# Cross-attention on one core: probabilities transposed by DMA instead of TensorE, values kept as two fp16 halves

## The edit

The transposes leave TensorE. A unit's two fp16 halves lie side by side in one padded buffer of 128 x 3,840, and one DMA transpose, issued on the sync queue, writes all 30 blocks to SBUF in fp16; there is no PSUM tile and no ScalarE copy for it any more. The values are stored once in float32, scaled by a power-of-range factor for each batch and key/value group, and split in `attend` by GpSimd into fp16 halves; the product with them now has 256 columns (one head) and fp16 on both sides. The scores use three PSUM halves of two banks in rotation. The high half of the probabilities moves from VectorE to ScalarE; the row shift and the row factor (with a power of -1 for the reciprocal) move from VectorE to GpSimd. The loops over units are unrolled, value products come six units behind the scores, and three instead of six pieces of Wo are split early.

```diff
-EARLY = 6
+EARLY = 3
...
+def load_value_part(eng, sh, k, v_scr, b, g):
+    chunks = slice(3 * k, min(3 * k + 3, CHUNKS - 1))
+    eng.dma_start(sh.v_raw()[:, chunks], v_scr[b, g, chunks].rearrange("c p n -> p c n")).then_inc(sh.v_ld[k], 16)
...
@@ project: the largest absolute value of each batch and group, in place of the values' low half
-                                nc.vector.tensor_tensor(v_out(s)[:, :, LO, :], op[:, s, :].rearrange("p (g d) -> p g d", g=KVH),
-                                                        v_out(s)[:, :, HI, :].bitcast(F32), ALU.subtract).then_inc(o_lo, 1)
+                                chunk = blocks[k][3] + i - KVH
+                                nc.vector.tensor_reduce(vmax[:, bass.ds(b, 1), chunk, :], op[:, s, :].rearrange("p (g d) -> p g d", g=KVH), AX.X, ALU.max,
+                                                        apply_absolute_value=True).then_inc(o_lo, 1)
...
@@ attend: buffers
-        ph = sb("probs_hi", [P, 2, UNITS, KCOLS], F16)
-        pl = sb("probs_lo", [P, 2, UNITS, KCOLS], F16)
-        PT = 5
-        pt = sb("probs_t", [P, PT, 2, 512], F32R)
+        PF, PR, HB, SLOTS = 3, 4, 3, 3
+        pf = sb("probs", [P, PF, KCOLS], F32)
+        pp = sb("probs_split", [P, PR, 2, PAD], F16)
+        pt = sb("probs_t", [P, HB, 2, CHUNKS, ROWS], F16)
+        v16 = sb("values_split", [P, 2, 2, CHUNKS, D], F16)
...
-        sc = stack.enter_context(nc.psum_tensor("scores", [P, 4, 512], F32))
-        TB, LAG = 3, 3
-        tb = stack.enter_context(nc.psum_tensor("probs_t_psum", [P, TB, 1024], F16))
-        oacc = stack.enter_context(nc.psum_tensor("out_acc", [P, 512], F32))
+        sc = stack.enter_context(nc.psum_tensor("scores", [P, SLOTS, HALF], F32))
+        oacc = stack.enter_context(nc.psum_tensor("out_acc", [P, 2, 512], F32))
...
+        SLOT_PV = 6
+        SLOT_LO = 2
+        SLOT_T = 3
...
@@ GpSimd
+            def split_values(j, k):
...
+                nc.gpsimd.tensor_scalar(vt[:], vraw[:, chunks], sh.v_scale[:, j:j + 1], None, ALU.mult).then_inc(v_step, 1)
+                pool.wait_ge(v_step, 2 * n + 1)
+                nc.gpsimd.tensor_copy(hi, vt[:]).then_inc(v_step, 1)
+                pool.wait_ge(v_step, 2 * n + 2)
+                nc.gpsimd.tensor_tensor(lo, vt[:], hi, ALU.subtract).then_inc(v_split, 1)
+            def row_shift(n):
+                pool.wait_ge(min_done, 2 * n + 2)
+                wait(pool, exp_done, 2 * n - 2)
+                nc.gpsimd.tensor_scalar(shift[:, n % 2:n % 2 + 1], mins[:, n % 2, 0:1], mins[:, n % 2, 1:2], None, ALU.min).then_inc(shift_done, 1)
+            def factor(n):
+                pool.wait_ge(exp_done, 2 * n + 2)
+                nc.gpsimd.tensor_scalar(tot[:, n % PF:n % PF + 1], sums[:, n % 2, 0:1], sums[:, n % 2, 1:2], 1.0 / P_SCALE, ALU.add, ALU.mult).then_inc(sum_done, 1)
+                pool.wait_ge(sum_done, n + 1)
+                nc.gpsimd.tensor_tensor(rk[:, n % PF:n % PF + 1], tot[:, n % PF:n % PF + 1], power[:], ALU.pow).then_inc(rk_done, 1)
...
+            for n in range(N_UNITS):
+                row_shift(n)
+                factor(n)
+                j, at = divmod(n, 16)
+                if 9 <= at < 9 + V_PARTS and j + 1 < B * KVH:
+                    split_values(j + 1, at - 9)
...
@@ sync queue
+            def transpose(n):
+                head = n // 2
+                sp.wait_ge(lo_done, n + 1)
+                wait(sp, pv_done, head + 1 - HB)
+                q = n % 2 * P
+                sp.dma_start_transpose(pt[:, head % HB].rearrange("p a c q -> p (a c) q")[:, :, q:q + P],
+                                       pp[:, n % PR].rearrange("p a n -> p (a n)")).then_inc(t_done[n % PR], 16)
...
@@ TensorE
-                for u in range(UNITS):
-                    for part, src in ((HI, ph), (LO, pl)):
-                        last = nc.tensor.transpose(tb[0:n, c % TB, part * 512 + u * P:part * 512 + (u + 1) * P],
-                                                   src[:, g.par, u, c * P:c * P + n], ident[:])
...
+            def scores(n):
...
+                for half in range(2):
+                    wait(pe, exp_done, 2 * n + half + 1 - SLOTS)
+                    for bank in range(2):
...
+            def value_products(head, chunks):
...
+                for c in chunks:
+                    n = rows_of(c)
+                    for k, (a, b) in enumerate(PAIRS):
+                        last = nc.tensor.matmul(oacc[:, head % 2, 0:ROWS], v16[0:n, j % 2, a, c, :], pt[0:n, head % HB, b, c, :],
+                                                start=c == 0 and k == 0, stop=c == CHUNKS - 1 and k == 2)
...
+            for n in range(END):
+                if n < N_UNITS:
+                    scores(n)
+                head, second = divmod(n - SLOT_PV, 2)
+                if 0 <= head < N_HEADS:
+                    value_products(head, range(8, CHUNKS) if second else range(8))
...
@@ ScalarE
-                nc.scalar.activation(pt[0:n, c % PT].rearrange("p h n -> p (h n)"), tb[0:n, c % TB, :], ACT.Copy).then_inc(e_done, 1)
...
+            def hi_part(n):
+                act.wait_ge(rk_done, n + 1)
+                wait(act, t_done[n % PR], 16 * (n // PR))
+                nc.scalar.activation(pp[:, n % PR, HI, 0:KCOLS], pf[:, n % PF, :], ACT.Copy, scale=rk[:, n % PF:n % PF + 1]).then_inc(hi_done, 1)
+            for n in range(N_UNITS + 1):
+                if n < N_UNITS:
+                    exps(n)
+                if n >= 1:
+                    hi_part(n - 1)
...
@@ VectorE
+            for n in range(END + 1):
+                if n < N_UNITS:
+                    least(n)
+                if 0 <= n - SLOT_LO < N_UNITS:
+                    lo_part(n - SLOT_LO)
...
@@ scratch
-    v_scr = nc.dram_tensor("values_scratch", (B, KVH, CHUNKS, P, 2 * D), F32, kind="Internal").ap()
+    v_scr = nc.dram_tensor("values_scratch", (B, KVH, CHUNKS, P, D), F32, kind="Internal").ap()
```

More of the change, by code:

```diff
@@ L58, in __init__ @@
         self.q_hi, self.q_lo = sem("q_hi"), sem("q_lo")
-        self.v_ld = [sem(f"v_loaded{k}") for k in range(5)]
+        self.v_ld = [sem(f"v_loaded{k}") for k in range(V_PARTS)]
         self.q_st = [sem(f"q_stored{p}") for p in range(2)]
@@ L63, in k_split, with v_raw @@
         return self.keys[:, 0:4 * KCOLS].rearrange("p (j h n) -> p j h n", j=2, h=2)
-    def v_split(self):
-        return self.values[:, 0:CHUNKS * 2 * D].rearrange("p (c h d) -> p c h d", c=CHUNKS, h=2)
+    def v_raw(self):
+        return self.values[:, 0:CHUNKS * D].bitcast(F32).rearrange("p (c d) -> p c d", c=CHUNKS)
     def q_split(self, par):
@@ L91, in first_load @@
     elif n < 7:
[L92 to L97, removed]
+        load_value_part(eng, sh, n - 2, v_scr, 0, 0)
     else:
@@ L154, in project @@
         ident_made, w_hi, w_lo = (sem(s) for s in ("ident_made", "w_hi", "w_lo"))
+        v_zero, v_top, v_all, v_scaled = (sem(s) for s in ("values_max_zeroed", "values_top", "values_top_of_all", "values_scaled"))
         wv_ld = [sem(f"wv_loaded{kc}") for kc in range(KC)]
@@ L238, in _ @@
             keep_x(B - 1)
+            pool.wait_ge(v_top, 1)
+            nc.gpsimd.partition_all_reduce(vtop[:, 1], vtop[:, 0], P, bass.bass_isa.ReduceOp.max).then_inc(v_all, 1)
             with pool.Fori(1, HEADS // 2) as t:
@@ L400, in take_q @@
                     nc.scalar.activation(qrows[:, par, half * 512:(half + 1) * 512], op[:, 2 * par + half, :], ACT.Copy, scale=-SCALE).then_inc(q_taken, 1)
+            for s in range(4):
+                act.wait_ge(st[s], 16 * per_slot[s] * (B + 1) + 48)
             with act.Fori(0, HEADS // 2 - 1) as t:
@@ L610 @@
 GROUPS = B * KVH * 4
-WARM = 6
 UNITS = 4
-STEPS_G = CHUNKS
+N_UNITS = GROUPS * UNITS
+ROWS = 2 * P
+N_HEADS = N_UNITS // 2
+PART = 8
 P_SCALE = 2.0 ** 14
+V_TOP = 2.0 ** 14
+V_TINY = 1e-30
+PAD = CHUNKS * P
+HALF = 1024
 def rows_of(c):
@@ L653, in attend, with scores_of @@
         sum_done, rk_done, hi_done, lo_done = (sem(s) for s in ("sum_done", "rk_done", "hi_done", "lo_done"))
-        t_done, e_done, pv_done, o_taken = (sem(s) for s in ("pt_done", "pt_taken", "pv_done", "o_taken"))
-        o_st, turn = sh.o_st, sem("sp_turn")
+        v_step, v_split = sem("values_step"), sem("values_split_done")
+        t_done = [sem(f"probs_transposed{k}") for k in range(PR)]
+        pv_done, o_taken = sem("pv_done"), sem("o_taken")
+        o_st = sh.o_st
         def wait(eng, s, value):
-            if not isinstance(value, int) or value > 0:
+            if value > 0:
                 eng.wait_ge(s, value)
[L662 to L703, removed]
+        def scores_of(n, half):
+            return sc[:, (2 * n + half) % SLOTS, 0:KEYS - HALF if half else HALF]
+        SLOT_PV = 6
+        SLOT_LO = 2
+        SLOT_T = 3
+        END = N_UNITS + SLOT_PV + 3
         block = stack.enter_context(nc.Block())
@@ L715, in _ @@
             for par in range(2):
                 pool.wait_ge(sh.q_st[par], 16 * (HEADS // 2 + 1))
```

(194 more changed lines are left out.)

187 lines of the change are left out of this document (49 added, 138 removed).

## What the kernel has to compute

```python
def attention(latents, context, Wq, Wk, Wv, Wo):          # 4 batches, 256 queries, 1601 + 256 keys
    hidden_states = jnp.concatenate([context, latents], axis=1)
    q = (latents @ Wq).reshape(b, q_len, 4, 8, 128)        # 32 heads, 4 key/value groups
    k = (hidden_states @ Wk).reshape(b, kv_len, 4, 128)
    v = (hidden_states @ Wv).reshape(b, kv_len, 4, 128)
    scores = jnp.einsum('bqhgd,bkhd->bhgqk', q, k) / sqrt(128)
    attn = softmax(scores.astype(float32), axis=-1)
    out = jnp.einsum('bhgqk,bkhd->bqhgd', attn, v)
    return out.reshape(b, q_len, 4096) @ Wo
x = x + attention(layernorm(x), ctx_4096, Wq, Wk, Wv, Wo)
x = x + ffn(layernorm(x))                                  # int8-quantized SwiGLU, 512 -> 256 -> 512
```

## Baseline

| | before |
|---|---|
| median of 3 runs (lowest to highest) | 2608.2 us (2600.87 to 2608.39) |
| span of the profiled execution | 2605.1 us |
| TensorE busy | 2534.3 us (97%) |
| VectorE / ScalarE / GpSimd busy | 1992.9 / 1724.3 / 107.4 us |
| chain that ended last: value products / scores / transposes | 27% / 24% / 17% of the span |
| DMA | 230.45 MB, mean 88 GB/s |

### Its profile

How to read it: one execution, slowest core, us unless ns; L and a number is a source line. 1 busy time by engine, 2 the same in 40 slices (tenths; PEclk the granted TensorE clock), 3 DMA queues, 4 the chain that set the end, 5 groups by cost and what they waited for, 6 DMA issues and landing times.

```text
span 2605.1 us, 49291 instructions
## 1 busy us (share of the span) xinstructions
PE 2534.3 (97%) x16994; PEld 2082.6 (80%) x16994; DVE 1992.9 (77%) x2810; ACT 1724.3 (66%) x2473; POOL 107.4 (4%) x123
## 2 busy tenths in 40 slices
PE   8999999979999999999999999999999999998996
PEld 6888878858888888888888888888888888887774
DVE  4334411179999999999999999999999999975776
ACT  4333222338888888888888888888888888884231
POOL 1000001140000000000000000000000000002100
PEclk9999999989999999999999999999999999999997
DMA  8676556431111202111121111202111120106331
GB/s 283 213 246 215 187 148 195 147 105 40 56 49 49 69 26 79 45 49 57 37 79 39 55 49 49 69 25 79 45 49 57 37 79 20 46 22 216 101 93 33
DMA packets 154957, 230.45 MB, mean 88 GB/s; under 512 B 13412, under 2 KB 111748, under 8 KB 154916
## 3 DMA queue, kind: packets, MB, share of 16 engines
q1 hardware_dynamic: 144388, 192.54, 22.7%
q0 software_dynamic: 10528, 37.37, 4.6%
HBM read 133.36 MB, written 96.52 MB: 88 GB/s over the span
## 4 chain that ended last, share of the span: by engine, by line
PE 72%; DVE 4%; DMA 2%; issue 1%; ACT 1%; POOL 0%; SPq 0%; DVEq 0%; ACTq 0%; POOLq 0%
PE out_acc L829 27%; PE scores L852 24%; PE probs_t_psum L842 17%; PE attn_acc L1439 4%; DMA raw_area<-heads_scratch 2%; DVE piece_mins L938 1%; DVE probs_lo L962 1%; PE gate_up_psum L1413 1%; DVE probs_hi L958 1%; DVE o_split L1378 0%; PE down_psum L1426 0%; ACT o_split L1225 0%; PE q_t_psum L1403 0%; DVE abs_max L1290 0%; DVE work L1295 0%
## 5 line engine op out<-in xcount | busy, mean ns | idle before, releaser
L900 ACT ACTIVATE probs_t<-probs_t_psum 128x1024 fp32r<-128x1024 f16 (+1 forms) x960 | 933.0, 1029 | 267.0 <-PE probs_t_psum L842 267.0
L829 PE MATMUL out_acc<-probs_t,values_area 128*128 128x512 f32 (+1 forms) x2880 | 798.4, 410 | 0.0
L852 PE MATMUL scores<-keys_area,queries_area 128*128 (+1 forms) x3072 | 698.9, 376 | 18.6 <-ACT probs L909 12.8
L852 PEld LDWEIGHTS scores<-keys_area,queries_area 128*128 128x128 f32 x3072 | 573.7, 190 | 147.0 <-ACT probs L909 14.3
L938 DVE TENSOR_REDUCE piece_mins<-scores 128x1 f32<-128x1024 f32 (+2 forms) x768 | 567.7, 795 | 114.6 <-PE scores L852 114.6
L909 ACT ACTIVATE probs<-scores,row_shift 128x1024 f32<-128x1024 f32 (+1 forms) x512 | 525.9, 1033 | 73.6 <-DVE row_shift L943 73.6
L829 PEld LDWEIGHTS out_acc<-probs_t,values_area 128*128 128x128 f32 (+1 forms) x2880 | 503.1, 189 | 85.5
L962 DVE SCALAR_TENSOR_TENSOR probs_lo<-probs,row_factor,probs_hi 128x1858 f16<-128x1858 f32 x256 | 555.6, 2170 | 9.0
L842 PE MATMUL probs_t_psum<-ident,probs_hi 128*128 128x128 f16 (+1 forms) x3840 | 489.8, 221 | 0.3 <-ACT probs_t L900 0.3
L842 PE MATMUL probs_t_psum<-ident,probs_lo 128*128 128x128 f16 (+1 forms) x3840 | 484.2, 219 | 0.0
L842 PEld LDWEIGHTS probs_t_psum<-ident,probs_hi 128*128 128x128 f16 (+1 forms) x3840 | 366.6, 99 | 97.9 <-issue 70.9
(11 more groups left out here) (156 smaller groups left out, 1770.4 us busy)
## 6 DMA issues: line engine op xcount, KB each, us to landing
keys_area<-keys_scratch SPq DMA_DIRECT2D x32, 929.0 KB, 6.0
values_scratch<-wo_area SPq DMA_DIRECT2D x56, 512.0 KB
keys_scratch<-wo_area SPq DMA_DIRECT2D x48, 512.0 KB
values_area<-values_scratch SPq DMA_DIRECT2D x64, 384.0 KB, 3.3
queries_scratch<-q_rows SPq DMA_DIRECT2D x32, 512.0 KB, 2.9
queries_area<-queries_scratch SPq DMA_DIRECT2D x64, 256.0 KB, 2.7
heads_scratch<-out_rows SPq DMA_DIRECT2D x64, 256.0 KB, 2.0
raw_area<-heads_scratch SPq DMA_DIRECT2D x64, 256.0 KB, 2.7
```

The lines of the kernel that those rows point to most:

```text
L829: last = nc.tensor.matmul(oacc[:], vs[0:n, c, a, :], pt[0:n, c % PT, b, :], start=c == 0 and k == 0, stop=c == CHUNKS - 1 and k == 2)
L852: last = nc.tensor.matmul(sc[:, n, 0:cols], qs[i.par][:, u // 2, a, (u % 2) * P:(u % 2 + 1) * P], rhs, start=k == 0, stop=k == 2)
L900: nc.scalar.activation(pt[0:n, c % PT].rearrange("p h n -> p (h n)"), tb[0:n, c % TB, :], ACT.Copy).then_inc(e_done, 1)
```

## Measured

Change in run time: -4.2%.

The changed kernel takes 2498.2 us (median of 4 runs, 2489.82 to 2506.6) against 2608.3 us: a ratio of 0.9581, 95% interval 0.9554 to 0.9607. It is faster by 110 us, where 318 us were forecast.

A forecast was written before the change was run, and what follows sets the result against it. TensorE was taken to bound the attention stage at 6.94 us a unit. After the change 5.7 us was picked between TensorE's 5.3 and DMA's over 7, saving 1.24 x 256 = 317 us from 2608: 2290 us, range 2160 to 2620.

The forecast's parts named there:

- TensorE needs 5.3 us a unit: Attention stage, TensorE without transposes: scores 2.54 us plus products 2.75 us, 5.3 us a unit, which would save 422 us.
- The shift now goes VectorE, GpSimd, ScalarE, and GpSimd's splitting of the values can hold it up: Attention stage, row shift's path over three engines: splitting on GpSimd might delay it; no size of its own was given.
- other effects that go either way: Whole kernel: an allowance of 10 us, up or down, beside the saving of 317 us.
- The DMA term: Attention stage, open term: transposes 3.5 us and other traffic 1.1 us a unit, over 7 us if nothing overlapped; 5.7 taken.
- the lower bound: DMA a unit at best: 983 KB of transposes at 283 GB/s, 3.5 us, plus 1.1 us for about 0.31 MB remaining.
- The strongest way to the other side: Transposes at half the best rate, 8 us a unit with other traffic; sync queue sets pace, 2890 us; chance of slower 0.24.

## Looking back

### Why the gain was a third of the forecast

The forecast was 2290 us, from 5.7 us a unit of 128 query rows; the kernel took 2498 us, 6.57 us a unit. The direction was right, and so was the main mechanism: 30 transposes a unit leave TensorE, which had been busy without a gap at 6.94 us a unit. **The main cause of the missing 208 us is the row shift on GpSimd.** With that one instruction put back on VectorE and nothing else undone, the kernel took 2302 us, 196 us less and 12 us from the forecast.

- **TensorE needs 5.3 us a unit: somewhat too high.** The forecast gave the products 2.75 us, half of the old time for matmuls of half the columns. They took 2.4 us (2.22 us for 21, 2.55 us for 24), and TensorE's work is 5.0 us a unit. With the shift on VectorE and half of the blocks left untransposed, TensorE was busy for all of a 500 us stretch at full clock, and the time was 2106 us.
- **"The shift now goes VectorE, GpSimd, ScalarE, and GpSimd's splitting of the values can hold it up": the step that failed, by its size.** The forecast named this wait but gave it no price; all that the sum held for it was 10 us of other effects that go either way. It cost 196 us. The shift is a link of every unit's chain: scores, minima, shift, exponentials, and the PSUM half that the exponentials free for the next scores. In 5 of 16 units the shift started only behind three splitting operations, 4.7 us together, that stood before it in GpSimd's program, the splitting of the next group's values into fp16 halves, and these units took 7.9 us against 5.4 us of their neighbours. With the splitting left out after the first of sixteen groups of values the kernel took 2345 us, 154 us less; with only half of the blocks transposed, leaving out the same splitting gave 207 us (2434 to 2227 us).
- **The shift itself, an operation of 128 x 1, had no price either.** On GpSimd it took 2.12 us when it began while VectorE computed the low half of the probabilities, which reads two SBUF operands, and 0.29 us otherwise (medians of 98 and 158); the mean was 1.0 us against 0.27 us on VectorE before. The Trainium skill, page "GPSIMD Engine Reference", section "8. Key points", says that GpSimd shares its SBUF interfaces with VectorE and contends with its instructions that have two SBUF inputs. The trace agrees: a shift of 2.12 us began beside a low half of 2.14 us and ended 0.17 us after it. No run took this delay away alone. With half of the blocks transposed in both, the shift on GpSimd without splitting stood at 2227 us and the shift on VectorE with splitting at 2106 us, so the shift on GpSimd costs 121 us there apart from the splitting; how much of that is the slow kind and how much the way through one more engine stays open.
- **The DMA term was of the right size, and in the changed kernel it is mostly hidden.** 5.7 us a unit had been taken between 4.6 us, from the best DMA rate of the kernel before, 283 GB/s, and over 7 us, from the landing of one load. With the shift on VectorE the attention stage took 5.8 us a unit, (2007.2 - 530.3) / 256, with the sync queue occupied for 97% of the time from 700 to 1900 us, and halving the blocks transposed then gave another 196 us. That a value picked between such bounds came out within 0.1 us is partly luck: the queue spent 5.1 us a unit on transposes and 0.6 us on loads and stores, where the lower bound had 3.5 and 1.1 us. In the changed kernel the same halving gave only 64 us, because there the shift's chain was the longer one: in 500 us TensorE waited 66 us for the exponentials and 16 us at the products. Two limits of nearly the same length hide each other: taking one away pays in full only when the other is gone.
- **The strongest way to the other side, transposes that take 8 us a unit, did not happen.** A transpose of 983 KB held the sync queue for a median of 4.64 us, 212 GB/s if that is its rate; from issue to landing it took 6.7 us. The Trainium skill, page "DMA: Bandwidth & Descriptors", section "Latency and other measured facts", which the prediction quoted, gives 261 GB/s for a DMA transpose with a non-contiguous middle dimension; the trace stayed below that.

What stays open is how much of TensorE's stands is owed to the loads of keys and values just ahead of them. With the shift on VectorE, the sync queue shows a transpose of 8.9 us there and 3.1 us for issuing the values, with later transposes behind them; a kernel with these loads on another queue was not tried.

### What to carry to other kernels

Before a small operation is moved to an idle engine, look at what else stands in that engine's program order and who waits for the small operation: a link of the loop's chain belongs on an engine that has nothing long in front of it. The idle share of an engine (GpSimd was busy 4% before) says nothing on how late its answer comes. And a DMA share near 100% is no proof of a DMA limit: halve the transfers and see, and halve them again once the other suspect is out of the way.

### What the runs showed of the hardware

- The DMA share of a stretch did not tell the limit. It stood at 0.99 in the changed kernel, and at 1.12, with 226 GB/s instead of 199, in the faster one with the shift on VectorE. The trace counts 1,004,644 packets under 512 bytes, against 13,412 before. Of these, 983,040 have 256 bytes, which is 256 transposes of 30 blocks with 128 rows, one packet for each row of a block; with 15 blocks a transpose the count fell by half of that, to 513,124. The rows of 1000 to 1500 us, the changed kernel first, then the one with the shift on VectorE (busy time and count of PE, PEld, DVE, ACT, POOL; then granted clock, DMA share, GB/s):

```profile
1000.00:1500.00 500.00, 418.14 (x2630) 333.89 (x2629) 355.73 (x287) 303.57 (x400) 244.40 (x301) 0.95 0.99 199
...
1000.00:1500.00 500.00, 442.48 (x2929) 369.65 (x2927) 407.35 (x404) 341.18 (x446) 178.27 (x245) 0.94 1.12 226
```

- A DMA transpose held the sync queue for 4.64 us with 30 blocks (median) and 1.59 us with 15, where the issue of a plain load of queries took 0.57 us. Twice the blocks took 2.9 times as long, and not because a transpose waited for the one before it: 59 transposes of 30 blocks found the queue idle for more than 1 us and the one before landed, and took 4.53 us (median). One of them, behind 3 us without work, in the changed kernel (start us, duration); why the longer one takes more than double stays open:

```profile
1087.44 0.57 SPq L780 DMA_DIRECT2D heads_scratch<-out_rows  x1
1090.98 4.48 SPq L788 DMA_TRANSPOSE probs_t<-probs_split  x1
```

- In the changed kernel the shifts and the conversions to fp16 on GpSimd that began during VectorE's low half, which reads two SBUF operands, ended behind it: 98 shifts of 128 x 1 took 2.12 us (median) instead of 0.29 us, and 68 conversions of 128 x 384 took 1.95 us instead of 0.50 us.
- A stand of TensorE can cost more than its length. After 3.73 us of standing, 24 products took 5.28 us instead of 2.80 us, at a granted clock of 0.50, the lower of the two levels (1.2 instead of 2.4 GHz). It did not follow each time: after 2.70 us of standing before 1194.23 us the granted clock of 1193 to 1198 us was 1.00. The granted clock of 1000 to 1500 us was 0.95 in the changed kernel and 1.00 where TensorE never stood.
